# Four-layer conditioned transformer block on eight cores: 128-row query-key products, another ranking of the attentions, context projections placed in the top-k stretch, values in two loads

### What does this kernel compute?

```python
# 16 items, T = 256 rows, C = 128, 16 heads of 8; context of 1601 rows
# layer 1
h = _self_attn(h, ...)                     # windows of 64, shifted by 32
scores = jnp.einsum('bqhd,bkhd->bhqk', q, k) / jnp.sqrt(D)
top_s, top_i = jax.lax.top_k(scores, 16)   # of 1601 keys
attn = jax.nn.softmax(top_s, axis=-1)
o = jnp.einsum('bhqk,bhqkd->bqhd', attn, vg)
x = x + swiglu(...)
# layer 2
x_sa = _attend(q, k, v) @ sa_proj_w + sa_proj_b       # self
kv = (context @ kv_w + kv_b)                          # 1601 rows
x_ca = _attend(q, k, v) @ ca_proj_w + ca_proj_b       # cross
x_ff = gelu(xm @ fc1_w + fc1_b) @ fc2_w + fc2_b
# layer 3
kv = (xkv @ Wkv + bkv)                                # 1601 rows
out = jnp.einsum('bhqk,bkhd->bqhd', softmax(q k), v)
return x_q + (out @ Wp + bp)
```

### What does the change do?

The products of queries and keys read 128 rows instead of 75 (79 in the windowed attention); GpSimd fills rows 64 to 127 of the operand tiles with zeros while the first layers run, and the loads of these tiles wait for that. The cross attentions get ranks that follow one another by 4 instead of 10 per instance, and the plan's lengths change. Context projection j now waits, in the plan, for score fill j + 4 of top-k, and its rank is 8 instead of 500 + j. The values of a cross attention are loaded as chunks 0 to 5 and then the rest, each with its own wait.

```diff
+ROWS_ALL, ROW_SPARE = 128, 64
...
+V_FIRST = 6
...
-        base = -1000 + 10 * (0 if layer == 0 else 3) + b + 5 if l == "s" else 10 * a
+        base = -1000 + 10 * (0 if layer == 0 else 3) + b + 5 if l == "s" else QUADS * a
...
-        add("SP", ("vload", l, a), 0.12, keys + ([last] if a > 0 else []), base - 4)
+        if l == "x":
+            passed = [(("pv", l, 4 * a - 1, V_FIRST // 2 - 1), 0.2)] if a > 0 else []
+            add("SP", ("vload", l, a), 0.06, keys + passed, base - 4)
+            add("SP", ("vrest", l, a), 0.12, keys + ([last] if a > 0 else []), base - 4)
+        else:
+            add("SP", ("vload", l, a), 0.06, keys + ([last] if a > 0 else []), base - 4)
...
-                    add("PE", ("fill", l, n, i), 0.23 if kind == "cross" else 0.5, after, rank,
+                    add("PE", ("fill", l, n, i), 0.22 if kind == "cross" else 0.5, after, rank,
...
-                    add("DVE", ("red", l, n, i), 0.67 if whole or kind != "cross" else 0.4, [(("fill", l, n, i), 0.15)] + free, rank,
+                    add("DVE", ("red", l, n, i), 0.56 if whole or kind != "cross" else 0.35, [(("fill", l, n, i), 0.15)] + free, rank,
...
-                add("PE", ("st", l, n, u), 0.24 if l == "x" else 0.4, after, rank, ("unit" if l == "x" else one, ("st", l, n, u)))
+                add("PE", ("st", l, n, u), 0.22 if l == "x" else 0.4, after, rank, ("unit" if l == "x" else one, ("st", l, n, u)))
...
-                    add("ACT", ("below", l, n, u), 0.63, ready_at + ([(("below", l, *earlier), 0)] if earlier else []), rank)
-                    add("PE", ("mask", l, n, u), 0.24,
+                    add("ACT", ("below", l, n, u), 0.54, ready_at + ([(("below", l, *earlier), 0)] if earlier else []), rank)
+                    add("PE", ("mask", l, n, u), 0.22,
...
-                add("ACT", ("exp", l, n, u), 0.66, ready_at, rank, ("probs", ("probs", l, n, c)) if first else None, [("st", l, n, u)])
+                add("ACT", ("exp", l, n, u), 0.56, ready_at, rank, ("probs", ("probs", l, n, c)) if first else None, [("st", l, n, u)])
...
-                    after = after + [(("vload", l, a), 6.0 if l == "x" else 2.2)]
+                    after = after + [(("vload", l, a), 4.0 if l == "x" else 2.2)]
...
+                if l == "x" and k == V_FIRST // 2 - 1:
+                    after = after + [(("vrest", l, a), 4.0)]
...
-                add("PE", ("pv", l, n, k), 1.15 if len(pair) == 2 else 0.65, after, base + g - 2 if l == "x" else base, takes,
+                add("PE", ("pv", l, n, k), 1.0 if len(pair) == 2 else 0.6, after, base + g - 2 if l == "x" else base, takes,
...
-        rank, part = 500 + j, n / T
-        add("SP", ("sidein", j), 0.06, [(("side", j - SIDE), 0.2)] if j >= SIDE else [], rank)
+        rank = B * QUADS
+        begun = ("fill", "x", *divmod(j + 4, HQ * QT))
+        add("SP", ("sidein", j), 0.06, [(begun, 0)] + ([(("side", j - SIDE), 0.2)] if j >= SIDE else []), rank)
...
-    ROWS_QUERY = {"topk": ROW_MASK, "cross": ROW_MASK, "self": ROW_MASK, "window": ROW_END}
+    rows_kept = {"topk": ROW_MASK, "cross": ROW_MASK, "self": ROW_END, "window": ROW_MASK}
...
+                    if l == "x":
+                        if a > 0:
+                            sp.wait_ge(pv_done[l], nth("pv", l, 4 * a - 1, V_FIRST // 2 - 1))
+                        after_context(layer, b)
+                        sp.dma_start(v_tile(l)[:, 0:V_FIRST, :], v_cross[layer][b, 0:V_FIRST * 128, :]
+                                     .rearrange("(c p) n -> p c n", p=128)).then_inc(v_loaded[l], 16)
+                    else:
+                        if a > 0:
+                            sp.wait_ge(pv_done[l], nth("pv", l, 4 * a - 1, len(lanes[l].pairs()) - 1))
+                        sp.wait_ge(stored[b], stores_until(b, STAGES.index(("qkv1", "qkv2")[layer])))
+                        sp.dma_start(v_tile(l)[:, :, :], v_self[b].rearrange("(c p) n -> p c n", p=128)).then_inc(v_loaded[l], 16)
+
+                def vrest(l, a):
+                    b, layer, _ = lanes[l].instances[a]
                     if a > 0:
                         sp.wait_ge(pv_done[l], nth("pv", l, 4 * a - 1, len(lanes[l].pairs()) - 1))
-                    if l == "x":
-                        after_context(layer, b)
-                        full = LC // 128
-                        sp.dma_start(v_tile(l)[:, 0:full, :], v_cross[layer][b, 0:full * 128, :]
-                                     .rearrange("(c p) n -> p c n", p=128)).then_inc(v_loaded[l], 16)
-                        sp.dma_start(v_tile(l)[0:SIZE[-1], full, :], v_cross[layer][b, full * 128:LC, :]).then_inc(v_loaded[l], 16)
-                    else:
-                        sp.wait_ge(stored[b], stores_until(b, STAGES.index(("qkv1", "qkv2")[layer])))
-                        sp.dma_start(v_tile(l)[:, :, :], v_self[b].rearrange("(c p) n -> p c n", p=128)).then_inc(v_loaded[l], 16)
+                    after_context(layer, b)
+                    full = LC // 128
+                    sp.dma_start(v_tile(l)[:, V_FIRST:full, :], v_cross[layer][b, V_FIRST * 128:full * 128, :]
+                                 .rearrange("(c p) n -> p c n", p=128)).then_inc(v_rest_loaded, 16)
+                    sp.dma_start(v_tile(l)[0:SIZE[-1], full, :], v_cross[layer][b, full * 128:LC, :]).then_inc(v_rest_loaded, 16)
...
-                    sp.dma_start(qs[l][g][0:ROW_MASK, :, :], q_parts[b, :, HQ * g:HQ * g + HQ, :]
+                    sp.dma_start(qs[l][g][0:rows_kept[kind], :, :], q_parts[b, 0:rows_kept[kind], HQ * g:HQ * g + HQ, :]
                                  ).then_inc(store["q_loaded"][l][g], 16)
...
-                        last = pe.matmul(out[:, at:at + c1 - c0], qs[l][g][0:rows_q, h, qt * 128:qt * 128 + 128],
-                                         ks[l][g][0:rows_q, h, c0:c1], start=True, stop=True)
+                        last = pe.matmul(out[:, at:at + c1 - c0], qs[l][g][0:ROWS_ALL, h, qt * 128:qt * 128 + 128],
+                                         ks[l][g][0:ROWS_ALL, h, c0:c1], start=True, stop=True)
...
-                                         ks[l][g][0:rows_q, h, c * 128:c * 128 + p], qs[l][g][0:rows_q, h, q0:q0 + width],
+                                         ks[l][g][0:ROWS_ALL, h, c * 128:c * 128 + p], qs[l][g][0:ROWS_ALL, h, q0:q0 + width],
...
-                        pe.wait_ge(v_loaded[l], (32 if l == "x" else 16) * (a + 1))
+                        pe.wait_ge(v_loaded[l], 16 * (a + 1))
                         take(pe, "pv", l, n)
+                    if l == "x" and k == V_FIRST // 2 - 1:
+                        pe.wait_ge(v_rest_loaded, 32 * (a + 1))
...
+            @block.gpsimd
+            def _(pool):
+                zero_spare(pool)
...
-    q_parts = dram("q_parts", [B, ROW_MASK, H, T], BF16)
+    q_parts = dram("q_parts", [B, ROW_END, H, T], BF16)
...
+        def zero_rows(pool, tiles, done):
+            for tile in tiles:
+                pool.memset(tile[ROW_SPARE:ROWS_ALL, :, :], 0.0).then_inc(done, 1)
...
+            sp.wait_ge(spare_zero_cross, 2 * QUADS)
             for g in range(QUADS):
                 sp.dma_start(ks_cross[g][ROW_SHIFT:ROW_MASK, :, :], p["k_rows_cross"]).then_inc(rows_loaded_cross, 16)
                 load_k(sp, ks_cross[g], k_cross[0], 0, g, k_loaded_cross[g])
...
+            sp.wait_ge(spare_zero_self, 2 * QUADS)
             for g in range(QUADS):
                 sp.dma_start(ks_self[g][ROW_SHIFT:ROW_MASK, :, :], p["k_rows_cross"][:, :, 0:T]).then_inc(rows_loaded_self, 16)
                 sp.dma_start(ks_self[g][ROW_MASK:ROW_END, :, :], p["k_rows_window"]).then_inc(rows_loaded_self, 16)
...
+                     lambda pool: zero_rows(pool, ks_cross + qs_cross, spare_zero_cross))
...
+                    lambda pool: zero_rows(pool, ks_self + qs_self, spare_zero_self))
```

More of the change, by code:

```diff
@@ L819, in net @@
         x_added = per_lane("x_added")
-        v_loaded = per_lane("v_loaded")
+        v_loaded, v_rest_loaded = per_lane("v_loaded"), sem("v_rest_loaded")
         stats_part, stats_ready, spread_ready, root_ready, rows_ready, x_turned, xt_ready = (
@@ L901, in qload @@
                 def qload(l, n):
-                    a, b, g, _ = lanes[l].steps[n]
+                    a, b, g, kind = lanes[l].steps[n]
                     layer = lanes[l].instances[a][1]
@@ L948, in _ @@
                 sp.wait_ge(set_once, 2)
-                does = {"vload": vload, "kload": kload, "qload": qload, "shiftD": shift_send, "store": keep_rows,
+                does = {"vload": vload, "vrest": vrest, "kload": kload, "qload": qload, "shiftD": shift_send, "store": keep_rows,
                         "sidein": side_bring, "sidekeep": side_keep, "out": out}
@@ L1037, in fill @@
                     out = psum[:, slot["fill", l, n, i][0]:slot["fill", l, n, i][-1] + 1, :].rearrange("p k n -> p (k n)")
-                    rows_q = ROWS_QUERY[kind]
                     for t, c0, c1, at in lanes[l].fills(n)[i]:
```

(21 more changed lines are left out.)

### What did one profiled run look like?

The page is one execution under the profiler, slowest core; times in us unless marked ns, Lnnn a source line. Parts: engine busy times, 40 slices in busy tenths (PEclk is TensorE's granted clock), DMA queues, the critical chain, the costliest instruction groups (busy, mean ns, idle before and its releaser), DMA issues.

```text
span 1158.0 us, 17670 instructions; the slowest of 8 cores (1144.3 to 1158.0 us)
## 1 busy us (share of the span) xinstructions
PE 938.6 (81%) x6385; PEld 507.5 (44%) x6414; DVE 757.5 (65%) x1234; ACT 659.6 (57%) x1252; POOL 118.5 (10%) x341
## 2 busy tenths in 40 slices
PE   5664987468556877777878887998999999999997
PEld 4442865346333332323433332454555455455453
DVE  0353501233788899999778998656666876786870
ACT  0332221244325685765455787885794786787686
POOL 0110001333434000000000000001100000000000
PEclk9956986656755796877666899798897997999898
DMA  3598700653432011102020211034133233214000
GB/s 100 140 174 222 151 18 1 170 133 94 96 102 73 1 38 38 24 15 70 0 81 1 59 38 39 2 71 112 25 80 70 59 71 77 54 43 102 12 2 6
DMA packets 75096, 77.10 MB, mean 67 GB/s; under 512 B 10139, under 2 KB 66651, under 8 KB 72883
## 3 DMA queue, kind: packets, MB, share of 16 engines
q1 hardware_dynamic: 75010, 75.97, 28.0%
HBM read 51.97 MB, written 23.78 MB: 65 GB/s over the span
## 4 chain that ended last, share of the span: by engine, by line
PE 42%; DVE 18%; DMA 7%; ACT 6%; issue 5%; SPq 3%; POOL 1%; another core or an unknown queue 0%; DVEq 0%; ACTq 0%; POOLq 0%
PE net_psum L1041 11%; PE net_psum L1085 11%; PE net_psum L1060 11%; DVE net_rest L1301 6%; DVE net_top_a L1297 5%; DVE net_top_b L1317 4%; ACT net_probs L1209 4%; DMA k_cross<-net_side_parts 3%; PE net_psum L1068 1%; DVE net_partial L1311 1%; PE net_psum L1167 1%; DMA qs_cross<-net_shift_rows_x 1%; PE net_psum L1158 1%; PE net_psum L1144 1%; PE net_psum L1114 1%
## 5 line engine op out<-in xcount | busy, mean ns | idle before, releaser
L1209 ACT ACTIVATE net_probs<-net_psum,net_exp_bias_plain 128x512 f32<-128x512 f32 (+1 forms) x464 | 283.0, 687 | 63.3 <-PE net_psum L1060 61.3
L1311 DVE TENSOR_REDUCE net_partial<-net_psum 128x1 f32<-128x512 f32 (+1 forms) x416 | 253.6, 664 | 70.9 <-PE net_psum L1041 70.0
L1041 PE MATMUL net_psum<-ks_cross,qs_cross 75*128 75x512 bf16 (+1 forms) x768 | 220.1, 376 | 29.8 <-DVE net_rest L1301 24.8
L1060 PE MATMUL net_psum<-qs_cross,ks_cross 75*128 75x256 bf16 (+1 forms) x1248 | 222.0, 290 | 21.9 <-ACT net_probs L1209 13.7
L1085 PE MATMUL net_psum<-net_probs,net_values_x 128*32 128x256 f32 (+1 forms) x2496 | 186.9, 418 | 14.6 <-ACT net_probs L1209 12.9
L1060 PEld LDWEIGHTS net_psum<-qs_cross,ks_cross 75*128 75x128 bf16 (+1 forms) x1248 | 112.7, 103 | 129.0 <-ACT net_probs L1209 64.7
L1209 ACT ACTIVATE net_probs<-net_psum,net_exp_bias_topk 128x512 f32<-128x512 f32 (+1 forms) x208 | 133.8, 685 | 59.7 <-PE net_psum L1068 42.6
L1196 ACT ACTIVATE net_below<-net_psum 128x512 bf16<-128x512 f32 (+1 forms) x208 | 115.6, 596 | 35.6 <-PE net_psum L1060 35.5
L1297 DVE MAX8 net_top_a<-net_psum 128x8 f32<-128x1601 f32 x64 | 116.7, 1824 | 25.7 <-PE net_psum L1041 25.5
L1041 PEld LDWEIGHTS net_psum<-ks_cross,qs_cross 75*128 75x128 bf16 x768 | 68.5, 105 | 118.7 <-DVE net_partial L1311 34.0
L1317 DVE MAX8 net_top_b<-net_rest 128x8 f32<-128x1601 f32 x64 | 116.9, 1826 | 1.7
(11 more groups left out here) (255 smaller groups left out, 960.7 us busy)
## 6 DMA issues: line engine op xcount, KB each, us to landing
ks_cross<-k_cross SPq DMA_DIRECT2D x72, 300.2 KB
net_values_x<-v_cross SPq DMA_DIRECT2D x6, 864.0 KB
k_cross<-net_side_parts SPq DMA_DIRECT2D x24, 192.0 KB
qs_cross<-q_parts SPq DMA_DIRECT2D x24, 150.0 KB, 7.0
v_cross<-net_side_rows SPq DMA_DIRECT2D x24, 144.0 KB
q_parts<-w_mod_sb SPq DMA_DIRECT2D x15, 192.0 KB, 2.2
q_parts<-w_first_sb SPq DMA_DIRECT2D x15, 192.0 KB, 2.3
qs_self<-q_parts SPq DMA_DIRECT2D x16, 150.0 KB, 3.2
```

The lines of the kernel that those rows point to most:

```text
L1041: last = pe.matmul(out[:, at:at + c1 - c0], qs[l][g][0:rows_q, h, qt * 128:qt * 128 + 128], ks[l][g][0:rows_q, h, c0:c1], start=True, stop ...
L1060: last = pe.matmul(bank("st", l, n, u)[0:p, i * width:(i + 1) * width], ks[l][g][0:rows_q, h, c * 128:c * 128 + p], qs[l][g][0:rows_q, h, ...
L1209: act.activation(probs[0:p, slot["probs", l, n, c][0], q0:q0 + BANK], bank("st", l, n, u)[0:p, :], ACT.Exp, bias=exp_bias["topk" if kind = ...
L1311: dve.tensor_reduce(out, psum[:, first_bank, 0:k * width].rearrange("p (k n) -> p k n", k=k), AX.X, ALU.max, negate=True).then_inc(s_free[ ...
```

### How long did it take before?

| | before |
|---|---|
| median of 3 runs | 1164.98 us (1163.15 to 1168.43) |
| profiled execution: time, span of its slowest core | 1159.9 us, 1158.0 us |
| TensorE busy (matmul) | 938.6 us (81%) |
| VectorE busy | 757.5 us (65%) |
| ScalarE busy | 659.6 us (57%) |
| GpSimd busy | 118.5 us (10%) |
| weight load of st, 75 rows (L1060), mean of 1248 | 103 ns |
| weight load of the mask, 128 rows (L1068), mean of 208 | 104 ns |
| granted TensorE clock, median of each die | 0.821, 0.817 |

### What did the forecast say?

It took the chain through the context projections to bound the stretch ahead of top-k, VectorE top-k, and TensorE the cross attentions. Gains of 17 + 6 + 2 + 2 = 27 us, less 4 for contention, gave 1142 us, between 1112 and 1168.

### Did it help?

Run time went up by 0.72%.

| | before | after |
|---|---|---|
| median | 1165.22 us (20 runs) | 1173.32 us (20 runs) |
| ratio of after to before | | 1.0072, 95% interval 1.0043 to 1.0101 |
| profiled execution: span of its slowest core | 1158.0 us | 1169.2 us |
| TensorE busy | 938.6 us | 879.3 us |
| VectorE busy | 757.5 us | 775.3 us |

A forecast was written before the change was run, and what follows sets the result against it.

The forecast's parts named there:

- the order: Whole kernel: projections 17 us, smoother top-k 6 us and next fills 2 us, less 4 us contention; 21 us of gain.
- smoother top-k: Inside top-k: one projection per score fill instead of bursts takes back 6 of VectorE's 25.5 us of waits.
- next fills: Cross attentions: letting the next instance's fills in among the last products gains 2 us, as TensorE is the limit.
- contention: Inside top-k: the projections fall where TensorE is also wanted, which costs 4 us.
- the clock: Cross attentions: fuller products may raise the granted clock of 0.89, which no row shows; given 2 us.
- Step 1: Ahead of and inside top-k: projections held back leave the path, 17 us; VectorE waits 6 us less for score fills.
- Step 2: Products of queries and keys: 53 rows of zeros change no duration by themselves; a possible higher clock gives 2 us.
- Step 3: Early layers, writing the zero rows: the prediction had no term for it.
- Step 4: Self attention of layer 2, loading the queries with more rows: the prediction had no term for it.
- Step 5: Cross attentions: next instance's fills among the last products give 2 us; values in two parts touch waits too short to count.
- The way to the other side: Top-k: 28 projections hold TensorE about 2 us each, VectorE waits for half; 1179 us; chance of slower 0.18.

### Why was the prediction wrong?

The forecast was 1142 us, faster; measured were 1173 us and a ratio of 1.0072 (1.0043 to 1.0101).

The main cause: the 128-row products gain 4.0% (with both by-products mended, 0.9634 of the kernel before with 128 rows against 1.0031 with 75), and the two by-products of the change take back 4.5% (1.0072 / 0.9634). The larger is the query load of 79 rows in the self attention of layer 2: with 80 rows instead, the changed kernel went from 1.0072 to 0.9767, 3.0%, and with the zeros brought by DMA in both kernels, on one chip, from 0.9908 to 0.9634, 2.8%. The other is the zero fills on GpSimd: with the zeros brought by DMA the changed kernel went to 0.9908, 1.6%, and with loads of 80 rows in both kernels from 0.9767 to 0.9634, 1.4%. The new order of the work is what is left, 1.0031 (0.9991 to 1.0071), no gain.

In the prediction's own terms, as shares of 1165 us: the order (projections, smoother top-k, next fills, less contention) was given 21 us of gain and measured as 4 us of loss, within its interval of nothing; the clock was given 2 us and measured about 46; the writing and loading of the new rows was given nothing and cost about 51. The last of these turned the sign: without it the kernel took 3.7% less than before.

**Step 1, the context projections leave the path ahead of top-k, 17 us, and VectorE waits 6 us less for score fills.** Right in place and about right in size: with 75-row products and the new order, top-k began at 273.2 us instead of 289.1, 15.9 us earlier, and at 128 rows holding the projections back moved it by 16.3 us (median of the cores). The 6 us came as well: holding the projections back took VectorE's waits for score fills from 23.3 to 17.0 us at 128 rows, and in the changed kernel they were 18.8 instead of 25.5 us. The latter is in part luck, as the higher clock shortens these waits too: 14.4 instead of 21.1 us with 128 rows in the old order. Wrong was to carry all this to the end. With 75 rows the last first-pass MAX8 came only 2.2 us earlier (707.7 and 709.9), with 37.6 us of waits for score fills. At 128 rows the other parts of the new order, ranks, lengths and value loads, made the top-k stretch 12 us longer, and the held-back projections lost behind top-k 12.6 of the 20.9 us that they had won by its end. The prediction took 4 us off for contention, and placed it inside top-k.

**Step 2, the zero rows change no duration.** True of the single instruction, but the step stopped there, and with the missing steps 3 and 4 it is what failed most. The clock was left at 2 us with the words that no row showed it. With 128 rows the mean granted clock was 0.88 instead of 0.82, and matmuls that the change doesn't touch went faster too (385 instead of 426 ns); from a ratio of 1.0031 to one of 0.9634 it is about 46 of 1165 us. This term was too small by a factor of more than twenty, and on the favourable side.

**Step 3, what the zeros cost to write: missing.** The prediction had no term for the fills. GpSimd was idle at that point, but VectorE wasn't: four normalising operations took 5434 ns each beside fills of 5506 ns, where they had taken 342 ns, the copies of the anchor likewise, and the attention part began at 218.9 instead of 199.0 us.

**Step 4, the query loads: missing.** The diff changes the loaded rows of one kind of attention from 75 to 79, by 5% of the bytes. The load fell to 25 GB/s, an estimated 6.3 us for each of 4 in a row, for two items; DMA issues behind them took 5.59 us for three instead of 1.13. TensorE waited 14.1 us around the first item and 23.3 us around the second, and with 80 rows 2.5 us and some 6 us. Around the second, from 816 to 832 us, the granted clock was down to 0.50.

**Step 5, the cross attentions ranked without a gap give 2 us, the values in two loads nothing.** Not tried apart from each other. Together with the placing of the projections they came to no measurable gain at 75 rows, and together without it to none at 128 rows: 0.9768 (0.9655 to 0.9881) against 0.9717 (0.9585 to 0.9849) on one chip.

**The way to the other side.** It was said to be the projections in top-k's way, 1179 us. The run with 75 rows and the new order, 1.0031, shows at most a trace of it, within its interval of nothing, and at 128 rows holding the projections back made VectorE wait less, not more. The slowdown that was measured came from elsewhere.

That the rows make the clock is shown by pairs of runs: 0.88 with 128 rows, 0.81 to 0.82 with 75, in the new order; 0.875 and 0.888 with 128 rows in the old order, 0.82 before. Why the chip grants it isn't shown; from 850 to 1000 us TensorE was as busy with 128 rows as with 75 (143.14 and 143.52 of 150 us), at a clock of 0.95 and 0.86.

### What carries over to other kernels?

A change that touches the shape of an operand has to be costed at everything that feeds the operand: who writes the new rows and which engine stands beside it, and into how many equal parts the new row count of each load can be cut. Count a DMA's rows before its bytes, since a load of 79 rows took an estimated 6.3 us where those of 75 and 80 landed in about 3. And if a profile shows a granted clock well under 1 in a stretch that TensorE limits, products with idle rows are worth filling with zeros as an experiment, before any reordering: here it was worth 4.0%, and the reordering nothing that could be measured. What a reordering wins at one landmark has to be followed to the end: of the 20.9 us that holding the projections back had won by the end of top-k at 128 rows, 8.3 us were left at the last reduction of the cross attentions.

### What did the runs show of the hardware?

- Matmuls over 128 rows instead of 75, the added ones zeros, raised the mean granted clock from 0.81 to 0.88. From 850 to 1000 us it was 0.95 instead of 0.86 with TensorE equally busy (143.14 and 143.52 of 150 us), and from 900 to 1100 us 1.00 in the changed kernel and 0.93 before.
- A DMA of 79 rows of 2 KB ran at 25 GB/s, at a busy share of 0.07 over the 16 DMA engines; the loads of 75 rows landed in 3.2 us before, those of the run with 80 rows in 3.1 us (medians of all query loads of the self attentions).
- A VectorE operation of 342 ns took 5434 ns beside a GpSimd fill of 5506 ns, and one over 4 columns, the negated mean, took 3992 ns.
